# Maxima over partitions by products on TensorE instead of GpSimd, a weight load in two transfers, and zero products during the load

**Trace summary.** The page is one execution under the profiler, slowest core; times in us unless marked ns, Lnnn a source line. Parts: engine busy times, 40 slices in busy tenths (PEclk is TensorE's granted clock), DMA queues, the critical chain, the costliest instruction groups (busy, mean ns, idle before and its releaser), DMA issues. The chain is left out here.

```text
span 1951.2 us, 96897 instructions
## 1 busy us (share of the span) xinstructions
PE 1604.1 (82%) x37476; PEld 1394.5 (71%) x37476; DVE 1711.8 (88%) x15318; ACT 793.7 (41%) x5544; POOL 110.7 (6%) x409
## 2 busy tenths in 40 slices
PE   7888888888888888888888888888888888888888
PEld 6777777777777777777777777777777777777777
DVE  7899898898988989898898988989899898988984
ACT  3554344443434444344343434444344343444431
POOL 0000000000000000000000000000000000000000
PEclk9999999999999999999999999999999999999999
DMA  6000000000000000000000000000000000000000
GB/s 240 3 3 3 4 6 3 6 3 3 6 3 6 3 3 6 3 6 3 6 3 4 6 3 6 3 3 6 3 6 3 6 3 3 6 3 6 3 4 7
DMA packets 7232, 19.93 MB, mean 10 GB/s; under 512 B 1136, under 2 KB 5616, under 8 KB 5872
## 3 DMA queue, kind: packets, MB, share of 16 engines
q1 hardware_dynamic: 6768, 13.73, 1.9%
HBM read 11.63 MB, written 2.10 MB: 7 GB/s over the span
## 5 line engine op out<-in xcount | busy, mean ns | idle before, releaser
L692 PE MATMUL gates<-hh,wh_lo 128*128 128x24 f16 x16384 | 748.2, 184 | 334.9 <-DVE hh L602 331.8
L692 PEld LDWEIGHTS gates<-hh,wh_lo 128*128 128x128 f16 x16384 | 550.5, 96 | 540.4 <-DVE hh L602 537.1
L699 PE MATMUL gates<-hh,wh_hi 128*128 128x4 f16 (+1 forms) x16384 | 671.6, 173 | 0.0
L572 DVE TENSOR_TENSOR_SCAN gates<-part_fac,gates 128x12 f32<-128x12 f32 x4096 | 567.8, 180 | 114.2 <-PE gates L699 107.3
L315 ACT ACTIVATE gates<-gates 128x4 f32<-128x4 f32 x1024 | 161.8, 158 | 977.6 <-DVE gates L572 977.5
L699 PEld LDWEIGHTS gates<-hh,wh_hi 128*128 128x128 f16 x16384 | 555.1, 96 | 0.0
L325 ACT ACTIVATE to<-gates 128x4 f32<-128x4 f32 x1024 | 177.3, 173 | 130.1 <-DVE gates L572 18.4
L599 DVE TENSOR_SCALAR to<-to 128x4 f32<-128x4 f32 x1024 | 174.0, 170 | 50.8
L585 DVE SCALAR_TENSOR_TENSOR addend<-gates,c_now 128x4 f32<-128x4 f32 x1024 | 167.7, 164 | 31.2
L591 DVE TENSOR_TENSOR_SCAN gates<-gates,addend 128x12 f32<-128x12 f32 x1024 | 194.9, 190 | 0.0
L318 ACT ACTIVATE addend<-gates 128x8 f32<-128x8 f32 x1024 | 182.0, 178 | 0.0
(11 more groups left out here) (133 smaller groups left out, 1602.5 us busy)
## 6 DMA issues: line engine op xcount, KB each, us to landing
rw_sb<-rw SPq DMA_DIRECT2D x2, 2048.0 KB, 21.8
sw_sb<-sw SPq DMA_DIRECT2D x3, 1024.0 KB, 12.7
outT<-osb SPq DMA_DIRECT2D x16, 128.0 KB, 2.1
x_sb<-xT SPq DMA_DIRECT2D x1, 1920.0 KB, 9.0
wh_sb<-wh SPq DMA_DIRECT2D x1, 1024.0 KB, 4.8
wx_sb<-wx SPq DMA_DIRECT2D x1, 1024.0 KB, 6.5
x_sb<-xT SPq DMA_DIRECT2D x1, 128.0 KB, 4.6
eye_sb<-eye SPq DMA_DIRECT2D x1, 64.0 KB, 5.3
```

What stands on the lines that cost most here:

```text
L572: return v.tensor_tensor_scan(dst, part_fac[:].rearrange("p c j -> p (c j)"), parts[q], 0.0, ALU.mult, ALU.add)
L692: mm(copies(q, m, n)[:, :, :, 0], wh_lo[:, c, (q * KC + m) * P:(q * KC + m + 1) * P], hh[:, c, 1:2, :].broadcast_to([P, n, B]), start=(m = ...
L699: last = mm(copies(q, m, n)[:, :, :, 0:2], wh_hi[:, c, (q * KC + m) * P:(q * KC + m + 1) * P], hh[:, c, :, :].rearrange("p (r j) b -> p r ...
```

**Old kernel.**

- time, median of 3 runs (lowest to highest): 1951.15 us (1951.01 to 1952.81)
- the profiled execution: time, span of its trace: 1953.03 us, 1951.2 us
- busy: PE, PEld (share of the span): 1604.1 us (82%), 1394.5 us (71%)
- busy: DVE: 1711.8 us (88%)
- busy: ACT: 793.7 us (41%)
- busy: POOL: 110.7 us (6%)

**Task.**

```python
xW = jnp.einsum('ntd,dk->tnk', x, Wx) + b
def step(carry, xw_t):
    prev_h, prev_c = carry
    a = xw_t + prev_h @ Wh
    i, f, o = (jax.nn.sigmoid(a[:, q * H:(q + 1) * H]) for q in range(3))
    g = jnp.tanh(a[:, 3 * H:])
    next_c = f * prev_c + i * g
    next_h = o * jnp.tanh(next_c)
    return ((next_h, next_c), next_h)
_, hs = jax.lax.scan(step, (h0, c0), xW)      # h0 = cond_1024
x = x + jnp.transpose(hs, (1, 0, 2))
x = x + mixture(x, cond_1024)                 # 2 shared experts, 8 routed ones, 2 chosen per token
```

**Modification.**

- The maxima over partitions no longer run on GpSimd. A column of maxima is the stationary operand of a product with the identity, which lays it out as a row in PSUM; VectorE reduces the row to one number; a product with a row of ones spreads the number to all partitions in PSUM, where VectorE reads it.
- For Wh these products stand among the products into `acc_lg` (ahead of `m == 3` and `m == 5`), and VectorE forms the scale before it copies `hw0`, not after. For Wx and x they stand behind steps 26 and 30 of the first tile, VectorE's reduction behind step 28; the scales are formed behind step 32, not 34.
- Wh is loaded and reduced in two halves; the identity is loaded from ScalarE's queue.
- TensorE starts with 56 products of zeros (128x128x128 in f16) while Wh loads.
- TensorE waits for the first scale before the products with Wx.

```diff
-SCALES = MAX_OF + 10
+TOP_ROW = MAX_OF + 2
+SCALES = MAX_OF + 8
+WARM_UP, ROW_AT, ALL_AT = 56, 3, 5
...
+        wh_row, wh_top = up_rt[0:1, 0:2 * P], xw_next[:, 0:1]
+        x_row, x_top = acc_lg[0:1, 0:2 * P], acc_lg[:, 2 * P:2 * P + 2]
...
-            for dst, src in ((wh_sb[:], wh), (cond_sb[:], condT)):
+            sp.dma_start(wh_sb[:, 0, :], wh[:, 0, :]).then_inc(s_lw0, 16)
+            for dst, src in ((wh_sb[:, 1, :], wh[:, 1, :]), (cond_sb[:], condT)):
                 sp.dma_start(dst, src).then_inc(s_lw, 16)
...
-            pool.wait_ge(s_setup, 1)
-            g.partition_all_reduce(wtop[:, 0:1], wmax[:, 0:1], P, RMAX).then_inc(s_top, 1)
...
-                if q == MAX_OF // HS:
-                    pool.wait_ge(s_setup, 3)
-                    g.partition_all_reduce(wtop[:, 1:3], wmax[:, 1:3], P, RMAX).then_inc(s_top, 1)
...
+            nc.scalar.dma_start(eye_sb[:], eye).then_inc(s_eye, 16)
...
+            v.memset(x_part[1][:], 0.0).then_inc(s_warm, 1)
...
+            dve.wait_ge(s_lw0, 16)
+            v.tensor_reduce(wmax[:, 0:1], wh_sb[:, 0, :], AX.X, ALU.max, apply_absolute_value=True).then_inc(s_setup, 1)
             dve.wait_ge(s_lw, 32)
-            v.tensor_reduce(wmax[:, 0:1], wh_sb[:], AX.XY, ALU.max, apply_absolute_value=True).then_inc(s_setup, 1)
-            dve.wait_ge(s_xwp0, 1)
-            link(v.tensor_copy(hw0[:], acc_lg[:, 0:GATES]))
...
+            v.tensor_reduce(wmax[:, 1:2], wh_sb[:, 1, :], AX.X, ALU.max, apply_absolute_value=True).then_inc(s_setup, 1)
+            dve.wait_ge(s_row, 1)
+            v.tensor_reduce(largest_of[:, 0:1], wh_row, AX.X, ALU.max).then_inc(s_one, 1)
             dve.wait_ge(s_top, 1)
-            power(slice(0, 1))
+            power(slice(0, 1), wh_top)
...
+            dve.wait_ge(s_xwp0, 1)
+            link(v.tensor_copy(hw0[:], acc_lg[:, 0:GATES]))
...
+                if s == TOP_ROW + 2:
+                    dve.wait_ge(s_row, 2)
+                    v.tensor_reduce(largest_of[:, 1:3], x_row.rearrange("p (j n) -> p j n", j=2), AX.X, ALU.max).then_inc(s_one, 1)
                 if s == SCALES:
                     dve.wait_ge(s_top, 2)
-                    power(slice(1, 3), lambda: ...)
+                    power(slice(1, 3), x_top, lambda: ...)
...
+            pe.wait_ge(s_warm, 1)
+            for _ in range(WARM_UP):
+                mm(up_sh[:, 0:TT], x_part[1][:, 0, :], x_part[1][:, 1, :], start=True, stop=True)
+            def to_row(row, j, at):
+                return mm(row[:, j * P:(j + 1) * P], wmax[:, at:at + 1], eye_sb[:], start=True, stop=True)
+            def to_all(top, at, n):
+                mm(top, ones[:], largest_of[:, at:at + n], start=True, stop=True).then_inc(s_top, 1)
...
             for m in range(MC):
+                if m == ROW_AT:
+                    pe.wait_ge(s_eye, 16)
+                    pe.wait_ge(s_setup, 2)
+                    to_row(wh_row, 0, 0)
+                    to_row(wh_row, 1, 1).then_inc(s_row, 1)
+                if m == ALL_AT:
+                    pe.wait_ge(s_one, 1)
+                    to_all(wh_top, 0, 1)
                 for c in range(KC):
                     last = mm(acc_lg[:, m * B:(m + 1) * B], wh_sb[:, c, m * P:(m + 1) * P],
...
+            pe.wait_ge(s_scale, 1)
             pe.wait_ge(s_xw0, 48)
...
+                if s == TOP_ROW:
+                    pe.wait_ge(s_setup, 4)
+                    to_row(x_row, 0, 2)
+                    to_row(x_row, 1, 3).then_inc(s_row, 1)
+                if s == TOP_ROW + 4:
+                    pe.wait_ge(s_one, 2)
+                    to_all(x_top, 1, 2)
```

More of the change, by code:

```diff
@@ L14 @@
 AX = mybir.AxisListType
-RMAX = bass.bass_isa.ReduceOp.max
 P = 128
@@ L141, in cond_resid_kernel @@
         iota_sb = sb("iota_sb", [P, NE])
-        wmax = sb("wmax", [P, 3])
-        wtop = sb("wtop", [P, 3])
+        wmax = sb("wmax", [P, 4])
+        largest_of = sb("largest_of", [1, 3])
+        ones = sb("ones", [1, P])
+        wh_row, wh_top = up_rt[0:1, 0:2 * P], xw_next[:, 0:1]
+        x_row, x_top = acc_lg[0:1, 0:2 * P], acc_lg[:, 2 * P:2 * P + 2]
         scale = sb("scale", [P, 4, 3])
@@ L194, in cond_resid_kernel @@
         s_setup = sem("vector_setup_done")
-        s_top = sem("max_over_partitions")
+        s_lw0, s_eye, s_warm = sem("first_half_of_wh_loaded"), sem("eye_loaded"), sem("zeros_ready")
+        s_row, s_one, s_top = sem("maxima_in_one_row"), sem("largest_of_all"), sem("largest_on_all_partitions")
         s_xwp0, s_xwc0 = sem("first_xw_product"), sem("first_xw_copied")
@@ L230, in _ @@
                 sp.dma_start(dst, src).then_inc(s_xw0, 16)
-            for dst, src in ((wr_sb[:], wr), (rb_sb[:], rb), (iota_sb[:], iota), (eye_sb[:], eye)):
+            for dst, src in ((wr_sb[:], wr), (rb_sb[:], rb), (iota_sb[:], iota)):
                 sp.dma_start(dst, src).then_inc(s_in, 16)
@@ L404, in link, with power @@
                 dve.wait_ge(s_link, done[0])
-            def power(at, *more):
-                link(v.tensor_scalar(scale[:, 0, at], wtop[:, at], 2.0 ** -40, None, ALU.max))
+            def power(at, top, *more):
+                link(v.tensor_scalar(scale[:, 0, at], top, 2.0 ** -40, None, ALU.max))
                 for ins in more:
@@ L420, in _ @@
             link(v.memset(fac[:, :, 0], 0.0))
+            link(v.memset(ones[:], 1.0))
             link(v.memset(c_now[:], 0.0))
@@ L423, in _ @@
             link(v.memset(hh[:], 0.0))
+            dve.wait_ge(s_lw0, 16)
+            v.tensor_reduce(wmax[:, 0:1], wh_sb[:, 0, :], AX.X, ALU.max, apply_absolute_value=True).then_inc(s_setup, 1)
             dve.wait_ge(s_lw, 32)
-            v.tensor_reduce(wmax[:, 0:1], wh_sb[:], AX.XY, ALU.max, apply_absolute_value=True).then_inc(s_setup, 1)
-            dve.wait_ge(s_xwp0, 1)
-            link(v.tensor_copy(hw0[:], acc_lg[:, 0:GATES]))
-            link(v.tensor_scalar(hw0[:, 0:HC], hw0[:, 0:HC], 2.0, None, ALU.mult))
-            v.tensor_copy(cexp[:].rearrange("p k (t b) -> p k t b", b=B),
-                          cond_sb[:].rearrange("p (k o b) -> p k o b", k=KC, o=1).broadcast_to([P, KC, TS, B])).then_inc(s_cond, 1)
+            v.tensor_reduce(wmax[:, 1:2], wh_sb[:, 1, :], AX.X, ALU.max, apply_absolute_value=True).then_inc(s_setup, 1)
+            dve.wait_ge(s_row, 1)
+            v.tensor_reduce(largest_of[:, 0:1], wh_row, AX.X, ALU.max).then_inc(s_one, 1)
             dve.wait_ge(s_top, 1)
-            power(slice(0, 1))
+            power(slice(0, 1), wh_top)
             for dst, src, by in ((unit, s_wh, 2.0), (s_wh_lo, s_wh, LO), (wh_g, s_wh, 2.0)):
@@ L441, in _ @@
             link(v.tensor_copy(part_fac[:, :, 2], one_unit.broadcast_to([P, HC])))
+            dve.wait_ge(s_xwp0, 1)
+            link(v.tensor_copy(hw0[:], acc_lg[:, 0:GATES]))
+            link(v.tensor_scalar(hw0[:, 0:HC], hw0[:, 0:HC], 2.0, None, ALU.mult))
+            v.tensor_copy(cexp[:].rearrange("p k (t b) -> p k t b", b=B),
+                          cond_sb[:].rearrange("p (k o b) -> p k o b", k=KC, o=1).broadcast_to([P, KC, TS, B])).then_inc(s_cond, 1)
             dve.wait_ge(s_xw0, 48)
@@ L634, in first_tile @@
                     dve.wait_ge(s_xmax, MAX_OF)
-                    v.tensor_reduce(wmax[:, 1:2], largest[:, NX:MAX_OF], AX.X, ALU.max).then_inc(s_setup, 1)
-                    v.tensor_reduce(wmax[:, 2:3], largest[:, 0:NX], AX.X, ALU.max).then_inc(s_setup, 1)
+                    v.tensor_reduce(wmax[:, 2:3], largest[:, NX:MAX_OF], AX.X, ALU.max).then_inc(s_setup, 1)
+                    v.tensor_reduce(wmax[:, 3:4], largest[:, 0:NX], AX.X, ALU.max).then_inc(s_setup, 1)
+                if s == TOP_ROW + 2:
+                    dve.wait_ge(s_row, 2)
+                    v.tensor_reduce(largest_of[:, 1:3], x_row.rearrange("p (j n) -> p j n", j=2), AX.X, ALU.max).then_inc(s_one, 1)
                 if s == SCALES:
                     dve.wait_ge(s_top, 2)
-                    power(slice(1, 3), lambda: v.tensor_scalar(scale[:, 0, 2:3], scale[:, 0, 2:3], 1.0, None, ALU.add))
+                    power(slice(1, 3), x_top, lambda: v.tensor_scalar(scale[:, 0, 2:3], scale[:, 0, 2:3], 1.0, None, ALU.add))
                 if s == SCALES + 1:
@@ L790, in mixture @@
                             last.then_inc(s_xwp, 1)
+            pe.wait_ge(s_warm, 1)
[5 more added lines that the diff above has]
+                mm(top, ones[:], largest_of[:, at:at + n], start=True, stop=True).then_inc(s_top, 1)
+            pe.wait_ge(s_lw0, 16)
             pe.wait_ge(s_lw, 32)
             for m in range(MC):
+                if m == ROW_AT:
[6 more added lines that the diff above has]
+                    to_all(wh_top, 0, 1)
                 for c in range(KC):
@@ L808, in _ @@
                 last.then_inc(s_xwp0, 1)
-            pe.wait_ge(s_in, 16 * 4)
+            pe.wait_ge(s_in, 16 * 3)
             pe.wait_ge(s_cond, 1)
```

**Estimate beforehand.** The prediction kept the 1024 serial steps and took TensorE to set the setup's end and VectorE's wait to lengthen the first tile. Setup 2.4 plus first tile 2.0 made 4.4 us less: 1946.8 us, range 1944.5 to 1950.0.

**Effect.** The edit hardly moved the run time (-0.21%).

| | before | after |
|---|---|---|
| time, median of 17 runs each (lowest to highest) | 1952.12 us (1950.87 to 1953.14) | 1948.14 us (1946.34 to 1950.47) |
| ratio (95% interval) | | 0.9979 (0.9972 to 0.9986) |
| the profiled execution: time, span | 1953.03, 1951.2 us | 1948.62, 1946.5 us |

The kernel is faster by 0.21% (0.14 to 0.28%), 4.0 us. The measured time lies in the range of the prediction (1946.8 us, 1944.5 to 1950.0).

A forecast was written before the change was run, and what follows sets the result against it.

The forecast's parts named there:

- TensorE, not GpSimd's maximum, ends the setup, and the zero products are what shortens it: Setup: removing GpSimd's maximum (out at 12.76 us) alone leaves the products as limit; zero products bring passes of 0.15 us.
- the forecast for that case: Setup, zero products bring no speed: 6.2 + 7.0 + 1.3 + 6.6 = 21.1 us; kernel about 1952 us; slower 0.03.
- The setup gains 2.4 us: Setup: the last product with Wx ends at 17.0 instead of 19.41 us, 2.4 us less.
- the 17.0 of the sum: Setup chain: loads (6.2), 32 passes (4.9), six added passes (0.9), eight products with Wx (5.0), ending at 17.0 us.
- a loss of speed ahead of the products: Setup: two-column products into acc_lg lose the speed before the products with Wx; 1.6 us go, change falls within 0.2%.
- The load comes 0.4 us later: Setup: one more transfer issue makes the loads 0.4 us later (6.2).
- The first tile gains 2.0 us: First tile: VectorE's 1.39 us wait goes, row and spread products cost perhaps 0.3, sparing the low clock gives 0.9.
- The low clock, which was to be spared for 0.9 us: First tile: three steps behind took about 0.3 us more each at clock 0.50; a gap of about 1.1 us may spare that.
- The forecast of 4.4 us less: Whole kernel: setup 2.4 us and first tile 2.0 us less, so 1946.8 us.

**Why the prediction was right.**

The main cause of the 4.0 us is two removals of nearly equal size. In the first tile VectorE no longer waits for GpSimd's maximum of Wx and x in the middle of the serial steps; with this part of the change alone the kernel was faster by 0.11% (0.02 to 0.20%). In the setup the zero products have TensorE at 2.4 GHz for the first 20 of its 32 passes into `acc_lg`, and the scale of Wh comes early enough that VectorE does not hold TensorE up; with this part alone the kernel was faster by 0.12% (0.03 to 0.21%). By the start of VectorE's write of `h_hi` in each step of the two profiled executions the first tile gives 1.9 us and the setup 1.2 to 1.4; other executions with the same code in the place in question put them at 0.9 to 1.9 and 0.1 to 1.4.

- *TensorE, not GpSimd's maximum, ends the setup, and the zero products are what shortens it.* Held, but it is half of the matter. With the zero products left out the ratio to the kernel before was 0.9998 (0.9989 to 1.0008), not 0.9979; the last product with Wx ended at 20.78 us, not 18.22 (the forecast for that case was 21.1), and the `wh_lo` of the last three gates started 2.56 us later. With only the maximum of Wh put back on GpSimd, the zero products kept, the ratio was 0.9995 (0.9985 to 1.0004): VectorE, waiting for GpSimd until 12.92 us, left the PSUM banks full and TensorE idle for 1.24 us. So the zero products and the quick maximum need each other; the forecast had only the first half.
- *The setup gains 2.4 us.* This step was mis-sized; the last product with Wx ended at 18.22 us, not at the 17.0 of the sum, against 19.41 before: 1.2 us. Of the terms, the load came out at 6.63 us, not 6.2, and the eight products at 5.66 us, not 5.0; the added products took 0.98 us (0.9 forecast) and the 32 passes 4.95 (4.9 forecast). That last agreement is luck: 20 passes took about 0.12 us each and the last 12 took 0.22, where the forecast had 0.15 throughout. What it had wrong is that TensorE's speed lasts: the granted clock was 1.00 when Wh came and 0.50 from 10 us on, through those 12 passes and four of the eight products. The prediction had named a loss of speed ahead of the products and priced it at 1.6 us in the products alone. With 64 columns in place of 2 in those passes the clock stayed at 1.00, the last product ended at 15.14 us, 3.1 us earlier than in the changed kernel, and step 5 came 2.87 us earlier; the ratio was 0.9972 (0.9961 to 0.9983).
- *The load comes 0.4 us later.* It came 0.7 us later (first pass at 6.53 us without zero products, 5.85 before). The zero products themselves ran until the first pass began, at 6.63 us, so they cost 0.1 us on top; with the setup part alone they ran longer, and the first pass began at 6.99.
- *The first tile gains 2.0 us.* 1.9 in the two profiled executions, with misses that cancel. The step around the scales fell from 4.00 to 2.50 us, 1.5 and not the 1.39 of the wait. The row products cost 0.13 us, not 0.3. The low clock, which was to be spared for 0.9 us, was spared for about 0.5: TensorE idled 0.99 us, and the next two steps still took 0.11 and 0.34 us more than usual, against 1.0 us over four steps before.

*Why the wait existed.* The maxima of each partition were ready at 69 us. GpSimd came to them only behind its work of step 31, at 82.35 us, and was done at 88.63, 6.3 us later; VectorE had waited since 87.28. In the timeline of GpSimd in the kernel before:

```profile
82.10 0.25 POOL L275 TENSOR_TENSOR x_new<-h_part,x_sb 128x32 f32<-128x32 f32 x1
88.26 0.37 POOL L290 PARTITION_ALL_REDUCE wtop<-wmax  x1 [5.91 <-issue]
```

In the changed kernel the way through TensorE takes longer from end to end, from the row products at 70.43 us to the end of the spread at 78.27, because it is spread over steps; but it begins 12 us earlier and is done 4 us before VectorE wants it at 82.23. With the kernel before changed in one constant, the scales formed behind step 38, the wait was gone with GpSimd's maximum as it was, and the steps 27 to 45 took 0.73 us above ordinary ones, less than with TensorE's route (1.26).

The forecast of 4.4 us less (from 1951.15 us, the median of three runs) lies near the measured 4.0 (from 1952.12, the median of 17) in part by luck. The profiled executions show 3.3 us by step 64, and a further 1.3 us lie behind the last step, where nothing was changed. There the kernel before took 39.06 us, but 37.8 us with only its scales formed later, as the changed kernel does, so those 1.3 us belong to that one execution and not to the change. Where the rest of the 4.0 us arises, some 0.7, no trace shows.

What stays open: how the time divides between the two parts to better than the intervals above; what the load in two halves and the changed order of VectorE's work give or cost, which were not run alone; and why the clock falls at other times in executions of the same code.

**What to carry to other kernels.**

A warm-up is worth only as much as the work behind it keeps the clock: look at the granted clock and at the time of a pass through the whole stretch up to the serial part, and widen thin products if they lose it: here 64 columns cost 0.13 us a pass where 2 cost 0.12. Before an operation is moved to another engine because someone waits for it, try to start it earlier or to want it later: here one constant took the wait away (the steps show it; the time, 0.9992 with 0.9983 to 1.0002, is not clear of the spread). A mark taken from one execution of each kernel can move by as much as the gain; run the parts alone, several times, before dividing a gain among them. When engines hand buffers round, an early scale helps also because it lets its reader go back to emptying banks.

**What the runs showed of the hardware.**

Where the profile of the kernel before shows a granted clock of 1.00 in the setup, TensorE ran at the slow rate: its passes took 0.22 us there, as long as the changed kernel's at 0.50. Its trace records a first change of the clock at 18.8 us; ahead of that the column stands at 1.00. This is the row, from busy time by stretch of the kernel before:

```profile
10.00:15.00 5.00, 5.00 (x25) 5.00 (x25) 1.84 (x13) 0.38 (x1) 0.38 (x1) 1.00 1.01 425
```

In 5 us there are 25 matmuls, as many as the changed kernel made at 0.50 (24 in its stretch of 10 to 15 us). The clock column can be trusted only once a change of it has been seen; before that, go by the time of a pass. The Trainium skill, in "TensorE: Matmul & The Clock Gate", section "Seeing it yourself", warns that the clock events of a trace have been observed to be unreliable on trn2. Here the recorded change fits the durations (the seventh product with Wx, from 17.96 us, takes 1.01 us, and the eighth, from 18.80, takes 0.61); it is the stretch ahead of it, with passes of 0.22 us at a column of 1.00, that misleads.

A gap of TensorE of about 1 us around the scales was followed by the low clock in the changed kernel (0.99 us of idling, then 0.59 over 84 to 88 us), and in the four other kernels with the same products (0.98 to 1.00 us of idling, and a step of 2.17 us soon behind it), but not in the kernel before with the scales later (1.00 us of idling, then this):

```profile
96.00:100.00 4.00, 3.01 (x72) 2.63 (x72) 3.54 (x34) 2.62 (x16) 0.00 (x0) 1.00 0.00 0
```

The length of the gap alone does not decide it in these runs; what does was not tried.

The maximum over partitions through TensorE and VectorE took 2.4 us from the end of VectorE's reduction to the reading of the scale (7.69 to 10.08 us) while TensorE was at speed, and 4.9 us (7.64 to 12.51) without the zero products. Part of the 4.9 us is a place in the queue: the row products began 1.5 us behind the reduction, after passes into `acc_lg`. GpSimd took 3.6 to 5.1 us for it in the setups of the runs (8.20 to 12.76 us before) and 5.9 to 6.5 us in the first tile, from the end of its work before. So among these passes the new route is quicker than GpSimd's with the clock up, and no quicker with it down. The Trainium skill, in "GPSIMD Engine Reference", section "When to use GPSIMD", lists a reduction across partitions among the things that only GpSimd can do; these runs differ: a maximum by a product with the identity and a reduction along the row does it too, in 2.4 us.
